# Three score steps on the diagonal instead of four, split projection units, and four smaller moves in a two-layer transformer kernel

## The chip, the cores and the metric

The kernel runs on eight cores of one Trainium2 chip, each of which takes one of the eight sequences of 2048 rows. The cores share nothing but the memory behind their DMAs. The metric is the device time in microseconds of the slowest core. The matrix engine is TensorE (PE in the rows), the vector engine VectorE (DVE), the activation engine ScalarE (ACT), and GpSimd is POOL; SP only issues DMAs.

## What is computed

```python
x = x + LN(attn0(LN(x)))          # layer 0: causal, 16 heads, latent 256, rope part of 32
x = x + LN(ffn0(LN(x)))           # 1024 -> 4096 -> 1024, quantised, with two biases
x = x + LN(attn1(LN(x)))          # layer 1: full attention, 16 heads of 64
x = x + LN(ffn1(LN(x)))           # ternary weights

# attn0
c_q, c_kv = x @ W_DQ, x @ W_DKV
Q = concat([c_q @ W_UQ, rope(c_q @ W_QR)]); K = concat([c_kv @ W_UK, rope(x @ W_KR)])
s = clip(Q @ K.T, -80, 80);  s = where(causal, s, -inf)
out = softmax(s / sqrt(96)) @ (c_kv @ W_UV) @ W_O
```

## The kernel before

Each core's program is written out by hand for every engine, with semaphores between them; the order in which an engine's instructions stand in its function is the order in which it runs them. The change touches five places.

**First attention.** The 16 heads go in pairs j = 0 to 7; heads 2j and 2j+1 lie side by side. A pair has four blocks of 512 queries (qb), and a block has 4qb+4 steps of 128 keys (kc), 40 steps for a pair and 320 in all. In a step TensorE writes the transposed scores of both heads, 128 keys x 512 queries each, into one of two halves of `psA` (`scores`, L850); ScalarE takes the exponential of the 1024 columns into one of ten buffers `pbuf` (L1079); VectorE clamps them (L1004). Four steps later (LAG0 = 4) TensorE multiplies the values by them (`product`, L890), and every second step or at fixed places it sums the denominators with a matrix of ones (`denominators`, L903); the third step of a block's second half is the first such place and takes four steps at once (32 matmuls). TensorE may start the scores of step n only when the exponential of step n-2 has released its half of `psA`. On the diagonal (kc from 4qb) only the queries from `off` on are wanted, so the four last steps of a block have 512, 384, 256 and 128 columns for each head, and VectorE also multiplies a triangle of 128 columns by a mask (L1011). A clamped `pbuf` counts in `v_p`.

Between these steps the projections of the next pair are made, in units of 512 columns: q (L871, emptied by ScalarE, L1087), k (emptied by VectorE, L987), and for the rope part c and s (VectorE, L990, L994, and L996 for their sum `qrot`). `UNIT_AT` says at which of the 40 steps a unit stands. It stands behind the scores and ahead of the product, and all units use the same bank of `psB`, so a unit waits until the one before it has been emptied. SP then copies the results into the operands of the next pair (L714 to L723), which the first scores of the pair wait for.

When a block ends, VectorE copies its sum (L1020) and takes the reciprocal of the denominators (L1025); POOL spreads it by DMA and multiplies.

**Prologue.** Ahead of the attention, 16 tiles of x are loaded (SP), measured (VectorE, L933), normalised (ScalarE, L1046), transposed (TensorE, L293) and copied to `lnT` (VectorE, L301). Projections of 512 rows (`dq`, `dkv`, `kr`, L799) and what is made from them (`rc`, `rs`, `q`, `k`, `v`, L821) stand between the transposes in an order that `JOBS` gives.

**Bias rows.** Between attention and feed-forward of layer 0, VectorE makes both biases integer and writes the matrix rows that carry the second one (L423 to L430) in pass 8 of 16.

**Pair weights.** In the second attention POOL loads the weights of the next pair of heads, `qwb` and `kwb`, in L1836, when the last projection of the pair before is done. They are cut from a 1024 x 1024 matrix of floats, 128 columns for each pair. TensorE projects unit by unit (L1892): units 0 to 3 use `qwb`, 4 to 7 `kwb`.

## Time and profile before

| | |
|---|---|
| three runs, median | 2207.92 us |
| three runs, all | 2207.58, 2207.92, 2413.91 us |
| profiled execution, its own time | 2205.38 us |
| its span, slowest core | 2203.5 us |
| spans of the other cores | 2196.3 to 2202.1 us |
| PE, ACT, DVE, POOL busy in the span | 91%, 61%, 53%, 21% |

The third run is one in which some cores ran at a lower clock; the median is not moved by it. The profile is of core 3. The execution's own time is 1.9 us longer than the span of its slowest core, since it counts from the launch; a change of the span is a change of the time.

### The profile page before, as it was taken

To read this page: it belongs to the slowest core of one execution; us is meant where nothing else is said; L and a number is where in the kernel's file an instruction comes from. 1 tells how busy PE (TensorE), PEld (TensorE's weight loads), DVE (VectorE), ACT (ScalarE), POOL (GpSimd) and SP (SyncE) were. 2 spreads that over 40 slices of the span, in tenths; PEclk is the share of its full clock that TensorE was granted. 3 is DMA by queue.
4 is the path that set the end of the run, shared out by engine and by line. 5 is a ranking of instruction groups with operands and counts; after the bars stand their busy time and mean duration, and the time that the engine had idled before them with its cause. 6 is when DMAs were issued, how large, how long until landed. Compare 5 with 4: busy or idle time off the path is not lost.

```text
span 2203.5 us, 58393 instructions; the slowest of 8 cores (2196.3 to 2203.5 us)
## 1 busy us (share of the span) xinstructions
PE 2008.9 (91%) x21861; PEld 918.2 (42%) x21861; DVE 1157.3 (53%) x1988; ACT 1347.2 (61%) x1423; POOL 468.8 (21%) x825
## 2 busy tenths in 40 slices
PE   4988888887999999998999999999888899999995
PEld 2444444433444444444433333333333344444442
DVE  4677777677852283015355555554355786544213
ACT  2588888845763245004399999999964582036302
POOL 2133323355311130004000000000115661130002
PEclk9999999999999999999999999999998999999998
DMA  9222121341766722220133444433320577622236
GB/s 228 56 57 46 45 50 44 101 148 58 248 215 226 196 73 68 73 72 7 29 92 94 101 105 103 94 92 93 64 68 1 176 226 257 204 76 77 77 106 219
DMA packets 158967, 240.30 MB, mean 109 GB/s; under 512 B 34564, under 2 KB 87204, under 8 KB 158568
## 3 DMA queue, kind: packets, MB, share of 16 engines
q1 hardware_dynamic: 123192, 180.87, 27.5%
q0 software_dynamic: 35504, 55.72, 10.3%
q8 instruction: 182, 2.98, 0.6%
q14 instruction: 89, 0.73, 0.1%
HBM read 183.97 MB, written 41.94 MB: 103 GB/s over the span
## 4 chain that ended last, share of the span: by engine, by line
PE 66%; ACT 14%; issue 8%; DVE 6%; DMA 2%; POOL 2%; ACTq 0%; DVEq 0%; SPq 0%; POOLq 0%
PE psA L1286 13%; PE psA L1328 9%; PE psB L1328 9%; ACT pbuf L2172 7%; PE psB L1286 6%; ACT pbuf L1079 6%; PE psB L1892 6%; PE psA L1941 5%; PE psB L1954 3%; PE psA L850 3%; PE psA L338 2%; PE psB L1966 2%; PE psA L1875 1%; PE psB L1364 1%; PE psA L1364 1%
## 5 line engine op out<-in xcount | busy, mean ns | idle before, releaser
L2172 ACT ACTIVATE pbuf<-psA,negb 128x1024 bf16<-128x1024 f32 x512 | 525.8, 1135 | 9.4 <-PE psA L1941 7.8
L1079 ACT ACTIVATE pbuf<-psA,nb 128x1024 bf16<-128x1024 f32 (+1 forms) x320 | 296.5, 986 | 42.0 <-PE psA L850 40.3
L1286 PE MATMUL psA<-xT,wb 128*128 128x512 bf16 x1408 | 312.7, 379 | 6.0 <-ACT xT L468 3.5
L1328 PE MATMUL psA<-wb,hbuf 128*128 128x512 bf16 x896 | 233.2, 381 | 0.5 <-DVE s_ss L1540 0.5
L1328 PE MATMUL psB<-wb,hbuf 128*128 128x512 bf16 x896 | 232.8, 381 | 0.0
L1941 PE MATMUL psA<-qpair,kpair 64*128 64x512 bf16 x1024 | 200.6, 386 | 18.4 <-ACT pbuf L2172 13.1
L1286 PEld LDWEIGHTS psA<-xT,wb 128*128 128x128 bf16 x1408 | 136.5, 98 | 169.4 <-issue 7.9
L1954 PE MATMUL psB<-pbuf,v_km 128*32 128x512 bf16 x2048 | 195.8, 383 | 0.7 <-ACT pbuf L2172 0.6
L1004 DVE TENSOR_SCALAR pbuf<-pbuf 128x1024 bf16<-128x1024 bf16 (+1 forms) x320 | 135.7, 429 | 83.3 <-ACT pbuf L1079 82.1
L850 PE MATMUL psA<-qA,kA 96*32 96x512 bf16 (+3 forms) x1280 | 125.7, 355 | 44.1 <-ACT pbuf L1079 39.2
L1286 PE MATMUL psB<-xT,wb 128*128 128x512 bf16 x640 | 144.7, 379 | 0.0
L1170 POOL DMA_DIRECT2D wq_scr<-wb x128 | 76.5, 597 | 280.3 <-ACT wb L1420 153.8
L1328 PEld LDWEIGHTS psA<-wb,hbuf 128*128 128x128 bf16 x896 | 87.6, 98 | 107.3 <-issue 2.8
L1328 PEld LDWEIGHTS psB<-wb,hbuf 128*128 128x128 bf16 x896 | 87.7, 98 | 106.3 <-issue 1.1
L890 PE MATMUL psB<-pbuf,v_km 128*32 128x512 bf16 (+3 forms) x1280 | 126.0, 350 | 1.8 <-issue 1.3
L850 PE MATMUL psA<-qB,kB 96*32 96x512 bf16 (+3 forms) x1280 | 125.4, 349 | 0.0
L1581 ACT ACTIVATE hbuf<-hscr 128x1024 bf16<-128x1024 int8 x64 | 67.5, 1055 | 91.0 <-DVE hscr L1516 90.5
L1941 PEld LDWEIGHTS psA<-qpair,kpair 64*128 64x128 bf16 x1024 | 52.6, 93 | 148.9 <-issue 128.1
L1526 DVE TENSOR_TENSOR sqacc<-sqacc,sqd 128x1024 f32<-128x1024 f32 x62 | 75.9, 1225 | 70.7 <-ACT sqd L1588 69.5
L774 POOL DMA_DIRECT2D rB<-rdn x128 | 72.1, 579 | 180.1 <-DVE rdn L1025 176.8
L1966 PEld LDWEIGHTS psB<-pbuf,ones 128*32 128x32 bf16 x4096 | 83.2, 97 | 50.9 <-issue 5.1
L1452 ACT ACTIVATE xT<-psB 128x512 f32<-128x512 f32 x8 | 4.3, 594 | 160.5 <-PE psB L1328 160.5
(272 smaller groups left out, 3157.1 us busy)
## 6 DMA issues: line engine op xcount, KB each, us to landing
wb<-wq_scr SPq DMA_DIRECT2D x144, 256.0 KB, 2.7
wq_scr<-wb POOLq DMA_DIRECT2D x128, 256.0 KB, 4.7
wraw<-w1t SPq DMA_DIRECT2D x32, 512.0 KB, 4.8
wraw<-w2t SPq DMA_DIRECT2D x32, 512.0 KB, 5.0
al_wf<-wupt SPq DMA_DIRECT2D x64, 256.0 KB, 3.0
al_wf<-wdnt SPq DMA_DIRECT2D x64, 256.0 KB, 2.9
wraw<-wupt SPq DMA_DIRECT2D x32, 512.0 KB, 5.0
wraw<-wdnt SPq DMA_DIRECT2D x32, 512.0 KB, 5.0
```

Source lines behind the costliest of these rows:

```text
L850: mm = e.matmul(k.psA[r * 32:(r + 1) * 32, lo + it.off:lo + 512], kk[j % 2][0:96, kc * 128 + r * 32:kc * 128 + (r + 1) * 32], q[j % 2][0:9 ...
L890: mm = e.matmul(pv[q * 32:(q + 1) * 32, it.off:512], k.v0[:, kc * D + j * 128 + q * 32:kc * D + j * 128 + (q + 1) * 32], p[:, hh * 512 + i ...
L1004: c = e.tensor_scalar(p[:, :, it.off:512], p[:, :, it.off:512], 1.0, CL_LO, ALU.min, ALU.max)
L1079: e.activation(k.pbuf[it.e % NP0][:].rearrange("p (h c) -> p h c", c=512)[:, :, it.off:512], slot.rearrange("p (h c) -> p h c", c=512)[:, ...
L1170: e.dma_start(out=f.wq[i], in_=f.wb[i % NW][:]).then_inc(k.s[f"ws{i % NW}"], 16)
L1286: mm = e.matmul(ff_pair(k, hc)[:, th * 512:(th + 1) * 512], f.wb[(p * 64 + 2 * hg + c // 4) % NW][:, (c % 4) * 256 + hx * 128:(c % 4) * 25 ...
L1328: return e.matmul(ff_bank(k, tt), f.hbuf[:, hc * 1024 + tt * 128:hc * 1024 + (tt + 1) * 128], w[:, (hc % 2) * 512:(hc % 2 + 1) * 512], sta ...
L1892: mm = e.matmul(l1_unit(k, j, u)[q * 32:(q + 1) * 32, :], w[:, dc * 128 + q * 32: dc * 128 + (q + 1) * 32], k.lnT1[nq // 2][:, dc * 1024 + ...
L1941: mm = e.matmul(k.psA[:, (n % 2) * 1024 + hh * 512: (n % 2) * 1024 + (hh + 1) * 512], kp[r:r + 64, kc * 128:(kc + 1) * 128], qp[r:r + 64, ...
L1954: mm = e.matmul(k.psB[q * 32:(q + 1) * 32, 0:512], l1_value(k, kc, j * 128 + q * 32, 32), p[:, hh * 512:(hh + 1) * 512], start=(kc == 0), ...
L1966: mm = e.matmul(k.psB[32 * c:32 * c + 32, 512:640], k.ones64[:, 16 - 16 * h:48 - 16 * h], p[:, h * 512 + c * 128:h * 512 + (c + 1) * 128], ...
L2172: e.activation(k.pbuf1[n % NP1][:], k.psA[:, (n % 2) * 1024:(n % 2 + 1) * 1024], AF.Exp, scale=1.0, bias=k.negb[j % 2][:]).then_inc(k.s["a ...
```

## The change

The diagonal of a block takes three steps: key tile d with 512 columns, key tile d+2 with its 256, and key tiles d+1 (384 columns) and d+3 (128 columns) together in one step of 512. A pair then has 36 steps. The mask is applied by one VectorE instruction that clamps below and takes the minimum with the mask, and the rest is clamped as before. A projection unit is split into its two halves of the inner dimension; the halves stand in two steps that follow each other, behind product and denominators. `UNIT_AT` is written anew. `JOBS1` is a second order for the first full round of the prologue, and two measurements of x change their places on VectorE. The second bias is made in the up-projection (hg 12) and waited for in the down-projection. The pair weights are laid out by the host so that each partition reads 1024 floats in a row, `qwb` and `kwb` are loaded as soon as units 3 and 7 are done, each, and unit 4 waits for `kwb` by itself.

```diff
-UNIT_AT = (("q", 0), ("q", 3), ("q", 6), ("q", 9), ("k", 11), ("k", 13), ("k", 19), ("k", 21),
-           ("c", 23), ("s", 25), ("c", 30), ("s", 32))
+UNIT_AT = (("q", 0), ("q", 3), ("c", 5), ("q", 7), ("s", 9), ("k", 12), ("k", 15), ("k", 18),
+           ("k", 21), ("q", 24), ("c", 26), ("s", 28))
...
-            for kc in range(4 * qb + 4):
-                it = add("e", "a_i", j=j, qb=qb, kc=kc)
+            shapes = [(0, None, ((kc, 0, 0, 512),)) for kc in range(4 * qb)]
+            d = 4 * qb
+            shapes += [(0, (0, 128), ((d, 0, 0, 512),)), (256, (256, 384), ((d + 2, 256, 256, 256),)),
+                       (0, (0, 256), ((d + 1, 128, 128, 384), (d + 3, 0, 384, 128)))]
...
+JOBS1 = (("dq", 0), ("dq", 1), ("rc", 0), ("rs", 0), ("T", 0), ("q", 0), ("k", 0), ("dkv", 0), ("T", 1), ("v", 0),
+         ("v", 1), ("dkv", 1), ("T", 2), ("v", 2), ("v", 3), ("v", 4), ("kr", 0), ("T", 3), ("v", 5), ("v", 6), ("v", 7))
...
-    order += [("dq", 0, 0), ("dq", 0, 1), ("T", 0, 4), ("dkv", 0, 0), ("T", 0, 5), ("dkv", 0, 1), ("T", 0, 6),
-              ("kr", 0, 0), ("T", 0, 7)]
+    order += [("dq", 0, 0), ("T", 0, 4), ("dq", 0, 1), ("T", 0, 5), ("dkv", 0, 0), ("T", 0, 6), ("dkv", 0, 1),
+              ("T", 0, 7), ("kr", 0, 0)]
...
     for it in items:
         scores(it)
-        if it.e in units:
-            unit(units[it.e])
         if it.e >= LAG0:
             product(steps[it.e - LAG0])
             for x in l0_ones_at(steps[it.e - LAG0]):
                 denominators(steps[x])
+        for lk in range(2):
+            if it.e - lk in units:
+                unit(units[it.e - lk], lk)
...
+        lo = it.off
+        if it.masked:
+            lo = it.masked[1]
+            d, w = p[:, :, it.masked[0]:lo], lo - it.masked[0]
+            e.scalar_tensor_tensor(d, d, CL_LO, k.mask2[:, 0:w].unsqueeze(1).broadcast_to([128, 2, w]),
+                                   ALU.max, ALU.min).then_inc(k.s["v_p"], 1)
+        c = e.tensor_scalar(p[:, :, lo:512], p[:, :, lo:512], 1.0, CL_LO, ALU.min, ALU.max)
+        c.then_inc(k.s["v_p"], 1)
...
+                if hg == 12 and b == 0:
+                    ff_second_bias(e, k)
...
-            if j:
-                e.wait_ge(k.s["t_f"], 16 * (j - 1) + PLACE[7] + 1)
-            for w, src in ((k.qwb, "qwt"), (k.kwb, "kwt")):
-                e.dma_start(out=w[:].rearrange("p (k m) -> p k m", m=128),
-                            in_=k.h[src][:, j * 128:(j + 1) * 128].rearrange("(k p) m -> p k m", p=128)
-                            ).then_inc(k.s["w_q"], 16)
+            for w, src, u, sem in ((k.qwb, "qwt", 3, "w_q"), (k.kwb, "kwt", 7, "w_k")):
+                if j:
+                    e.wait_ge(k.s["t_f"], 16 * (j - 1) + PLACE[u] + 1)
+                e.dma_start(out=w[:], in_=k.h[src][j * 128:(j + 1) * 128, :]).then_inc(k.s[sem], 16)
```

On TensorE, in the diagonal of the second block of the first pair (qA, qB and kA, kB are the operands of the two heads, `w_uqb` and `w_ukb` the weights of q and k units), the program before reads:

```order
L850 MATMUL psA<-qA_105,kA_107 32x384 x4
L850 MATMUL psA<-qB_106,kB_108 32x384 x4
L871 MATMUL psB<-c_qb,w_uqb 32x512 x8
L890 MATMUL psB<-pbuf_121,v_km 32x512 x4
L850 MATMUL psA<-qA_105,kA_107 32x256 x4
L850 MATMUL psA<-qB_106,kB_108 32x256 x4
L890 MATMUL psB<-pbuf_122,v_km 32x512 x4
L850 MATMUL psA<-qA_105,kA_107 32x128 x4
L850 MATMUL psA<-qB_106,kB_108 32x128 x4
L871 MATMUL psB<-c_kvb,w_ukb 32x512 x8
L890 MATMUL psB<-pbuf_123,v_km 32x512 x4
```

and the changed one, there:

```order
L863 MATMUL psA<-qA_105,kA_107 32x256 x4
L863 MATMUL psA<-qB_106,kB_108 32x256 x4
L904 MATMUL psB<-pbuf_120,v_km 32x512 x4
L883 MATMUL psB<-c_qb,w_uqb 32x512 x4
L863 MATMUL psA<-qA_105,kA_107 32x384 x4
L863 MATMUL psA<-qA_105,kA_107 32x128 x4
L863 MATMUL psA<-qB_106,kB_108 32x384 x4
L863 MATMUL psA<-qB_106,kB_108 32x128 x4
L904 MATMUL psB<-pbuf_121,v_km 32x512 x4
L883 MATMUL psB<-c_qb,w_qrsb 32x512 x4
```

The two narrow steps have become one of 512 columns for each head, and between two steps' scores there is a unit of four matmuls behind the product instead of one of eight ahead of it.

On VectorE, in the first block of the first pair (all of it diagonal), before:

```order
L1004 TENSOR_SCALAR pbuf_116<-pbuf_116 128x1024
L1011 TENSOR_TENSOR pbuf_116<-pbuf_116,s_mask_125 128x2x128
L1004 TENSOR_SCALAR pbuf_117<-pbuf_117 128x2x384
L1011 TENSOR_TENSOR pbuf_117<-pbuf_117,s_mask_125 128x2x128
L1004 TENSOR_SCALAR pbuf_118<-pbuf_118 128x2x256
L1011 TENSOR_TENSOR pbuf_118<-pbuf_118,s_mask_125 128x2x128
L1004 TENSOR_SCALAR pbuf_119<-pbuf_119 128x2x128
L1011 TENSOR_TENSOR pbuf_119<-pbuf_119,s_mask_125 128x2x128
```

and after the change:

```order
L1027 SCALAR_TENSOR_TENSOR pbuf_116<-pbuf_116,s_mask_125 128x2x128
L1029 TENSOR_SCALAR pbuf_116<-pbuf_116 128x2x384
L1027 SCALAR_TENSOR_TENSOR pbuf_117<-pbuf_117,s_mask_125 128x2x128
L1029 TENSOR_SCALAR pbuf_117<-pbuf_117 128x2x128
L1027 SCALAR_TENSOR_TENSOR pbuf_118<-pbuf_118,s_mask_125 128x2x256
L1029 TENSOR_SCALAR pbuf_118<-pbuf_118 128x2x256
```

Eight instructions have become six, and each column is now passed over once instead of the triangles twice.

On TensorE in the prologue (tp_ln is a normalised tile that is transposed, `w_dqb` and `w_krb` weights of projections), from the last transpose of the first half of x on, before:

```order
L799 MATMUL psB<-lnT,w_krb 64x512 x8
L293 MATMUL psB<-s_identB,tp_ln_144 128x128 x8
L799 MATMUL psB<-lnT,w_dqb 128x512 x8
L293 MATMUL psB<-s_identB,tp_ln_143 128x128 x8
L821 MATMUL psA<-c_qb,w_qrb 128x512 x2
L821 MATMUL psA<-c_qb,w_qrsb 128x512 x2
L799 MATMUL psA<-lnT,w_dqb 128x512 x8
```

and after the change:

```order
L293 MATMUL psB<-s_identB,tp_ln_144 128x128 x8
L811 MATMUL psB<-lnT,w_krb 64x512 x8
L811 MATMUL psB<-lnT,w_dqb 128x512 x8
L811 MATMUL psA<-lnT,w_dqb 128x512 x8
L833 MATMUL psA<-c_qb,w_qrb 128x512 x2
L833 MATMUL psA<-c_qb,w_qrsb 128x512 x2
L293 MATMUL psB<-s_identB,tp_ln_143 128x128 x8
```

The two projections and the two rope products now all stand ahead of the transpose of the ninth tile.

## Rows read from the trace of the kernel before

**Rows 1.** Stages: window, length, busy us (instructions) of PE, PEld, DVE, ACT, POOL; PEclk.
```profile
0.00:105.00 105.00, 72.02 (x384) 34.13 (x384) 59.37 (x109) 42.56 (x57) 23.15 (x66) 0.97 0.58 139
105.00:457.00 352.00, 292.95 (x6658) 162.32 (x6659) 251.89 (x576) 308.07 (x348) 110.31 (x155) 0.99 0.26 64
545.00:1041.00 496.00, 483.23 (x2336) 221.42 (x2336) 213.55 (x303) 203.48 (x226) 87.78 (x185) 1.00 0.43 133
```

**Rows 2.** ScalarE busy in the windows of head pairs 3, 6, 7; sum of all eight.
```profile
239.33:283.94 44.61, 38.74 (x44) 1.00 0.20 47
...
373.18:415.68 42.50, 38.39 (x44) 1.00 0.22 49
415.68:455.10 39.42, 36.53 (x40) 1.00 0.55 163
sum 348.72, ACT 308.04; mean ACT 38.50
```

**Rows 3.** ScalarE's exponentials by shape, 106 to 456 us.
```profile
L1079 ACT ACTIVATE pbuf<-psA,nb 128x1024 bf16<-128x1024 f32 x224 | 236.1, 1111 | 40.4 <-PE psA L850 39.2 <-issue 0.9
L1079 ACT ACTIVATE pbuf<-psA,nb 128x768 bf16<-128x768 f32 x32 | 28.8, 900 | 0.0
L1079 ACT ACTIVATE pbuf<-psA,nb 128x512 bf16<-128x512 f32 x32 | 22.3, 697 | 0.7 <-PE psA L850 0.7
...
L1079 ACT ACTIVATE pbuf<-psA,nb 128x256 bf16<-128x256 f32 x32 | 15.4, 482 | 0.9 <-PE psA L850 0.4
```

**Rows 4.** ScalarE in order of time, pair 3: two exponentials behind an idle stretch.
```profile
266.34 2.12 ACT L1079 ACTIVATE pbuf<-psA,nb 128x1024 bf16<-128x1024 f32 x2 [1.29 <-PE psA L850]
```

**Rows 5.** TensorE in order of time: a unit; a step with a burst of denominators.
```profile
248.60 0.62 PE L871 MATMUL psB<-c_qb,w_uqb 128*32 128x512 bf16 x8
249.03 0.40 PE L890 MATMUL psB<-pbuf,v_km 128*32 128x512 bf16 x4
...
433.14 0.40 PE L850 MATMUL psA<-qA,kA 96*32 96x512 bf16 x4 [0.17 <-ACT pbuf L1079]
...
433.79 0.63 PE L903 MATMUL psB<-pbuf,ones 128*32 128x128 bf16 x32
434.47 0.40 PE L850 MATMUL psA<-qA,kA 96*32 96x512 bf16 x4
```

**Rows 6.** VectorE by shape, 106 to 456 us: the mask.
```profile
L1011 DVE TENSOR_TENSOR pbuf<-pbuf,s_mask 128x256 bf16<-128x256 bf16 x128 | 42.5, 332 | 14.1 <-DVE pbuf L1004 0.9
```

**Rows 7.** End of pair 1 in order of time: rope sum, last copy by SP.
```profile
188.21 0.69 DVE L996 TENSOR_TENSOR qrot<-rt,rt 128x512 bf16<-128x512 f32 x1
...
190.19 0.57 SPq L723 DMA_DIRECT2D kA<-krot  x1
```

**Rows 8.** DMA issues: count, size, us to landing.
```profile
kA<-krot SPq DMA_DIRECT2D x7, 128.0 KB, 2.7
```

**Rows 9.** Prologue in order of time.
```profile
44.13 1.29 DVE L933 BATCH_NORM_STATS2 bn<-xin 128x6 f32<-128x512 f32 x2 [3.04 <-DMA xin<-x]
...
47.41 1.24 ACT L1046 ACTIVATE tp_ln<-xin,s_ln_nmr,s_ln_rstd 128x1024 bf16<-128x1024 f32 x1 [5.67 <-POOL s_ln_nmr L759]
...
48.80 3.57 PE L799 MATMUL psB<-lnT,w_dqb 128*128 128x512 bf16 x8 [6.11 <-DVE lnT L301]
...
52.17 1.06 PE L293 MATMUL psB<-s_identB,tp_ln 128*128 128x128 bf16 x8
```

**Rows 10.** Between attention and feed-forward, VectorE at the bias rows.
```profile
502.61 0.17 DVE L423 MEMSET row<- 128x128 bf16 x1
...
505.32 1.27 DVE L375 BATCH_NORM_STATS2 pbn<-psA 128x6 f32<-128x512 f32 x2
```

**Rows 11.** Second attention: POOL issues the last pair's key weights.
```profile
1490.26 0.87 POOL L1836 DMA_DIRECT2D kwb<-kwt  x1 [5.62 <-ACT pbuf L2172]
```

**Rows 12.** Second attention: ScalarE in the windows of head pairs 5 and 6.
```profile
1426.18:1492.88 66.70, 65.93 (x66) 1.00 0.37 97
1492.88:1564.20 71.32, 66.10 (x66) 0.95 0.31 84
```

More of the change, by code:

```diff
@@ L576, in l0_plan @@
     items, counts = [], {"a_i": 0, "v_i": 0}
-    steps = 0
+    steps = made = 0
     def add(kind, sem, **what):
@@ L589, in l0_plan @@
         for qb in range(4):
-            for kc in range(4 * qb + 4):
-                it = add("e", "a_i", j=j, qb=qb, kc=kc)
-                it.e = steps
-                it.first, it.last = kc == 0, kc == 4 * qb + 3
-                it.off = max(0, kc * 128 - qb * 512)
+            shapes = [(0, None, ((kc, 0, 0, 512),)) for kc in range(4 * qb)]
+            d = 4 * qb
+            shapes += [(0, (0, 128), ((d, 0, 0, 512),)), (256, (256, 384), ((d + 2, 256, 256, 256),)),
+                       (0, (0, 256), ((d + 1, 128, 128, 384), (d + 3, 0, 384, 128)))]
+            for x, (off, masked, parts) in enumerate(shapes):
+                it = add("e", "a_i", j=j, qb=qb)
+                it.e, it.x = steps, x
+                it.first, it.last = x == 0, x == len(shapes) - 1
+                it.off, it.masked, it.parts = off, masked, parts
                 it.block = j * 4 + qb
+                made += 2 if masked else 1
+                it.made = made
                 steps += 1
@@ L668, in l0_ones_at @@
 def l0_ones_at(it):
-    kc = it.f["kc"]
-    if kc % 2 == 0 or kc == 1:
-        return []
-    return [it.e - x for x in range(3 if kc == 3 else 1, -1, -1)]
+    if it.x >= 3 and it.x % 2:
+        return list(range(it.e - (3 if it.x == 3 else 1), it.e + 1))
+    return list(range(it.e - (it.x if it.x < 3 else 0), it.e + 1)) if it.last else []
 def den_spread(dst, src, c):
@@ L840, in scores @@
         slot_free(it)
-        j, qb, kc = it.f["j"], it.f["qb"], it.f["kc"]
-        if kc == 0 and (j == 0 or qb == 0):
+        j, qb = it.f["j"], it.f["qb"]
+        if it.first and (j == 0 or qb == 0):
             e.wait_ge(*l0_heads_done(k, j, qb))
@@ L887, in product @@
         pv = k.psB[:, (it.block % 2) * 512:(it.block % 2 + 1) * 512]
-        for q in range(4):
-            hh = q // 2
-            mm = e.matmul(pv[q * 32:(q + 1) * 32, it.off:512],
-                          k.v0[:, kc * D + j * 128 + q * 32:kc * D + j * 128 + (q + 1) * 32],
-                          p[:, hh * 512 + it.off:(hh + 1) * 512], start=it.first, stop=it.last)
+        for kc, col, query, w in it.parts:
+            for q in range(4):
+                lo = q // 2 * 512 + col
+                mm = e.matmul(pv[q * 32:(q + 1) * 32, query:query + w],
+                              k.v0[:, kc * D + j * 128 + q * 32:kc * D + j * 128 + (q + 1) * 32],
+                              p[:, lo:lo + w], start=it.first, stop=it.last and kc == 4 * it.f["qb"] + 3)
         mm.then_inc(k.s["t_pv"], 1)
@@ L899, in denominators @@
         p = k.pbuf[it.e % NP0]
-        diag = it.f["kc"] - 4 * it.f["qb"]
         for h in range(2):
-            for c in range(max(diag, 0), 4):
-                mm = e.matmul(k.psB[32 * c:32 * c + 32, 1024:1152], k.ones64[:, 16 - 16 * h:48 - 16 * h],
-                              p[:, h * 512 + c * 128:h * 512 + (c + 1) * 128],
-                              start=it.first and h == 0, stop=h == 1 and diag == c)
+            for kc, col, query, w in it.parts:
+                for c in range(query // 128, 4):
+                    lo = h * 512 + col + c * 128 - query
+                    mm = e.matmul(k.psB[32 * c:32 * c + 32, 1024:1152], k.ones64[:, 16 - 16 * h:48 - 16 * h],
+                                  p[:, lo:lo + 128], start=it.first and h == 0,
+                                  stop=h == 1 and kc == 4 * it.f["qb"] + (0, 1, 1, 3)[c])
         mm.then_inc(k.s["t_on0"], 1)
@@ L1029, in l0_vector @@
         clamp(it)
+        if it.e in units:
+            unit(units[it.e])
         if it.e >= LAG0 and steps[it.e - LAG0].last:
@@ L1033, in l0_vector @@
             norm(done, 1)
-        if it.e + 1 in units:
-            unit(units[it.e + 1])
     for part in range(2):
@@ L1081, in l0_scalar @@
                          scale=EXP_SCALE, bias=k.nb80[:]).then_inc(k.s["a_i"], 1)
-            u = units.get(it.e)
+            u = units.get(it.e - 1)
             if u is not None and u.kind == "q":
@@ L2295 @@
         b2=f32(inputs["L0_ffn_b2"]), identF=identF,
[L2296 to L2297 removed]
+        qwt=pairs(f32(inputs["L1_attn_q_w"]).T),
+        kwt=pairs(f32(inputs["L1_attn_k_w"]).T),
         vwt=np.ascontiguousarray(f32(inputs["L1_attn_v_w"]).T),
```

99 lines of the change are left out of this document (48 added, 51 removed), and 2 rows, old and new, of the table SEMS.

## The prediction

> **What bounds the kernel now.** I read the profile by stages first. TensorE is busy 483 of 496 us in the first feed-forward, where the change adds one VectorE group only; in the first attention it is busy 293 of 352 us, ScalarE 308 [rows 1]. So this stage belongs to ScalarE with gaps. The next view is ScalarE alone, pair by pair: the eight pairs last 348.7 us, ScalarE works 308.0 of them and is idle 40.7; a pair like the fourth takes 44.6 us with 38.7 busy, the seventh (no rope units) 42.5, the last (no units at all) 39.4 with 2.9 idle [rows 2]. The idle time stands ahead of exponentials and is ended by TensorE's scores: 39.2 us before the 1024-column ones, 40.3 in all [rows 3]. The reader should see that units are the larger part of the gaps (5.9 us with twelve, 2.9 with none) and that the narrow steps are the rest.
>
> Then the order of time. Two exponentials of 1024 columns behind each other take 2.12 us, so the period is 2.12 - 1.11 = 1.01 us; the idle stretch ahead of them, 1.29 us, follows the narrow end of a block and a unit's wait [rows 4]. TensorE's side of a step: scores and product are issued in 0.65 us (433.14 to 433.79), the burst of 32 denominators in 0.68, eight matmuls of a unit in 0.43 (248.60 to 249.03), and TensorE needs about 0.17 us from the end of an exponential to its next matmul [rows 5]. The step with the burst is 1.33 us long, and the pair in which it stands shows few gaps. So a TensorE step may be about 1.2 to 1.3 us before ScalarE feels it. A usual odd step has half a burst, 0.34: 0.99 us; with a whole unit 1.42, too long; with half a unit 1.20, just within.
>
> **The change part by part.**
>
> *Diagonal in three steps.* A block's four exponentials last 1111 + 900 + 697 + 482 = 3190 ns, the three new ones 1111 + 697 + 1111 = 2919 [rows 3]. That is 0.27 us for 32 blocks, 8.7 us of ScalarE, which bounds here, so it counts whole. Columns, and so TensorE's work, stay the same. The difference is what one instruction costs beside its columns. The Trainium skill ("VectorE: DVE Perf Modes", section "The TRN2 errata — SBUF-src ops pay a fixed extra latency per instruction") gives ScalarE 172 cycles at 1.2 GHz on top of the columns for a PSUM source, 0.14 us, which makes 4.6 us of the 8.7 and a time 4 us later than mine; the shapes in this trace have 0.27 between them.
>
> *Gaps of the narrow steps.* An exponential of 256 columns (0.48 us) is over before TensorE has put out the next full scores and its product (0.65) [rows 3, 5]. The last pair has nothing but this and loses 2.9 us [rows 2]. With widths 1024, 512, 1024 only one step of 0.70 is left in a block, its neighbours are full, and its own scores are half as long. I keep 1.0 of the 2.9.
>
> *Units in halves.* Pairs 0 to 5 have twelve units each. Three losses go: the 0.43 us in one step, the position between scores and product, and the wait for the bank, since a unit and its successor now stand two to three steps apart with the emptying behind the first clamp that follows. What stays late: at steps 10 and 28 a half unit meets the burst of 32, 0.65 + 0.68 + 0.21 = 1.54 us, about 0.3 lost at each; steps 0, 12 and 21 have half a burst and a half unit, 1.20, some 0.05 each; one 20-matmul burst with a half at step 6, 0.1. That is 0.9 of unit losses in a pair, with 1.0 from above 1.9 idle for 5.9 before. Pairs 0 to 5 get 1.9, pair 6 1.3, pair 7 1.0: together 13.7 for 40.7 before, a gain of 27.0.
>
> *Handing over a pair.* The last s unit stands 8 steps before the pair's end both times, but now as halves in steps 28 and 29, and one of the eight steps is short. VectorE empties it behind step 28's exponential. In the trace the rope sum starts at 188.21, SP issues the last copy at 190.19, and it lands 2.7 us later [rows 7, 8]: 4.7 us from the start of the sum. From the exponential of step 28 the sum starts about 1.3 us on, so 6.0 us; the scores of the next pair want it after steps 29 to 34, 5 x 1.01 + 0.70 = 5.8. That is level. Only three of the seven hand-overs wait for a fresh sum; I charge 0.3 us to each, 1 us. Behind these copies on SP stand only the next pair's.
>
> *VectorE.* Eight instructions for an all-diagonal block become six. The fused one has no row; the nearest is the mask multiply, 128x256 in 0.33 us [rows 6]. As quick as that per column it would be 0.33 and, at 512 columns, 0.33 to 0.69 (the rope sum of 512 columns, also with two inputs, takes 0.69 [rows 7]). A pair of heads sums 31.5 us of VectorE in 44.6 (252 by 8) [rows 1]; at the upper end it stays at 31, at the lower it falls to 29, and the pair now lasts 39 to 40. With products four steps behind, both are hidden; if this cover is gone, each clamp that is late by more than 1.5 us holds a product, and the scores queued behind it. I take nothing.
>
> So the stage gains 8.7 + 27.0 - 1 = 34.7 us; I take 34, for the small delays not listed.
>
> *Prologue.* TensorE waits 6.11 us for tile 7, does one projection in 3.57 us and only at 52.17 transposes tile 8, whose normalised rows were ready at 47.41 + 1.24 = 48.65 [rows 9]. VectorE had stood for x since 41 and began its measurement at 44.13; tile 7's copy was queued behind that wait. Now tile 7 is copied first and both projections and the rope products run in the wait, so tile 8 can go at 48.9: 3.3 us. The second projection and the two products also leave the part behind it, where TensorE is busy 72 of 105 us [rows 1], so half of that may show. Sum 4.5; ends are 0, where x itself is late, and 6.
>
> *Bias.* From 502.61 to 505.32 VectorE does six small things [rows 10]; only the first bias (0.15) stays. TensorE and ScalarE wait for VectorE in turns here, and the second half of its next input comes late anyway: 1.5 us, ends 0 and 2.6. In the up-projection the 2.6 us fall into a stage where VectorE works 213.6 of 496 us [rows 1]. The added wait of TensorE at the down-projection, ahead of the matmul with the bias row and all behind it, is met four of the sixteen passes (hg) earlier.
>
> *Pair weights.* The last `kwb` is issued 5.62 us behind the instruction before it on POOL [rows 11], and TensorE waits for both loads. The window of pair 6 is 71.3 us long for 66.7 of pair 5, with ScalarE busy 66 us in both and a granted clock of 0.95 for 1.00 [rows 12]. So 4.6 us go, whether the gap on POOL stays or not: `kwb` is needed only at unit 4, some 12 us later. POOL's wait for unit 3 is new; behind it stand `kwb` and the bound of the next pair, which waited for unit 7 before too. 4.6 us, ends 3 and 5.
>
> Sum: 34 + 4.5 + 1.5 + 4.6 = 44.6 us. The profiled execution took 2205.4 us, so 2160.8; it lies 2.5 under the median of the runs, 2207.9, against which I give **2163 us**.
>
> **The rivals.** *A: the gaps move to TensorE.* TensorE works 293 us in a stage that is to last 314; half units come in 24 of 36 steps, and the short steps leave no play. For it: a step of 1.20 us has next to no margin. Against: the last pair runs near ScalarE's pace through its burst. Then idle time falls only from 40.7 to 27, the stage gains 21.4, and the time is 2176.
>
> *B: the sides bring little.* x is late on the slowest core and the bias time was covered, so 6 us of the sum go; with late hand-overs, 1 us at each of seven in place of 1 in all, 6 more. 2175 with both.
>
> *C: slower.* The fused instruction has no fast form with its broadcast mask. VectorE's 31 us of a pair contain twelve of them; it becomes the bound from where twelve exceed the spare 39.5 - 27 = 12.5 us, 1.0 us each, and the kernel loses from (44.6 - 27) / 12 = 1.5 us each. At 1.8 us, over five times the mask's 0.33 [rows 6], a pair lasts 48.6, 4 us longer: the stage loses 32, the sides bring back 11, 2229. The rope product's 0.69 for 512 columns speaks against it.
>
> *D: more than I count.* The idle time falls to 8 us and the prologue brings 6: 2155.
>
> *E: a part does nothing.* The gap on POOL could come ahead of a `qwb` instead: with that late by 5.6 us nothing is won there, 2168, inside the range.
>
> **How the numbers follow.** The forecast, 2163 give or take 7, gets 0.50, A 0.13, B 0.11, D 0.18, E 0.04, C 0.04. Two per cent is 44 us, about what a measurement of this kernel tells from no change, and the border, 2163.8, runs through the forecast: faster is 0.55 of it and D, 0.46; slower by as much is most of C, 0.03; the rest, 0.51, is within. The range takes in A, B, D and E with a few us around them and leaves out C: 2149 to 2181.
>
> **What would show it.** Right: ScalarE's idle time before exponentials at 12 to 16 us; pairs of 39 to 40 us; no stall in pair 6 of the second attention; first exponential 4 us earlier; the bn_stats behind pass 8 follow at once. Wrong: TensorE waits for clamps, or the fused instruction above 0.7 us; copies of `qrot` landing behind the last exponential of a pair; idle stretches of 0.5 us at many steps and not only at 10 and 28.

## The result, and the profile after

The changed kernel takes 2173.53 us (median of 2173.45, 2173.53 and 2248.01) where the kernel before takes 2207.92: a ratio of 0.9841, 95% interval [0.9813, 0.9870]. The gain is 34.4 us; 44.9 were predicted. The time is inside the range, above the 2170 that "2163 give or take 7" reaches. The largest term, the idle time of the first attention, was put too high, the gain of the second attention did not hang on the edit that it was ascribed to, and a cost at the end was missing. In some executions some cores ran at a lower clock; the ratios leave these executions out, and where few are left their intervals are wide, so that the comparisons below rest on stage lengths in the profiled executions.

Where the time went, as the median of the eight cores (the least and the greatest core are 3 to 4 us apart in the first attention; in the second 5.2 us before and 0.4 after, in the last stage 0.1, elsewhere 1 to 3):

| stretch | before | after | change | predicted |
|---|---|---|---|---|
| measurement of tile 8 to first exponential | 62.2 | 58.8 | -3.4 | -4.5 |
| first to last exponential, first attention | 347.2 | 322.4 | -24.8 | -34 |
| to the first up-projection | 86.6 | 85.4 | -1.2 | -1.5 |
| first feed-forward | 553.0 | 553.3 | +0.3 | 0 |
| second attention | 534.0 | 528.7 | -5.3 | -4.6 |
| to the second up-projection | 99.1 | 98.3 | -0.8 | 0 |
| second feed-forward to the end | 475.9 | 478.4 | +2.5 | 0 |

The stages of the slowest core, 5, stand beside those of [rows 1] (window, length, then busy us of PE, PEld, DVE, ACT, POOL):

```profile
0.00:105.40 105.40, 72.81 (x400) 34.75 (x404) 59.90 (x109) 42.45 (x57) 23.16 (x66) 0.97 0.58 142
105.40:430.60 325.20, 285.22 (x6628) 166.15 (x6622) 245.68 (x508) 301.49 (x316) 110.12 (x155) 0.99 0.28 66
517.00:1013.00 496.00, 483.29 (x2337) 221.85 (x2336) 215.02 (x306) 204.19 (x226) 86.16 (x183) 1.00 0.43 133
```

ScalarE's exponentials by shape in the second of these windows; they answer to [rows 3]:

```profile
L1098 ACT ACTIVATE pbuf<-psA,nb 128x1024 bf16<-128x1024 f32 x256 | 272.0, 1115 | 24.2 <-PE psA L863 21.6 <-PE psB L918 0.7 <-issue 0.4
L1098 ACT ACTIVATE pbuf<-psA,nb 128x512 bf16<-128x512 f32 x32 | 22.0, 686 | 1.2 <-PE psA L863 0.6
L1106 ACT ACTIVATE qA<-psB 128x512 bf16<-128x512 f32 x28 | 16.6, 593 | 0.0
```

Their busy time fell from 236.1 + 28.8 + 22.3 + 15.4 = 302.6 us to 294.0: 8.6 us, where 8.7 were forecast. The idle time ahead of them fell from 42.0 to 25.4 us, by 16.6, where 27.0 were forecast. So the whole miss of this stage is in the idle time. What TensorE, which has to end it, waits for on core 5 in this window (engine, line, what was waited for: us, times, longest):

```profile
PE psA L863 <- ACT pbuf L1098: 12.9, 43, 0.8
PE psB L883 <- ACT qA L1106: 11.8, 18, 0.9
PE psB L883 <- DVE rt L1009: 2.5, 7, 0.4
```

The first row is TensorE ahead of ScalarE, as it should be. In the second, TensorE stands before a unit because ScalarE has not yet emptied the q unit before it. In the kernel before, this wait came to 1.3 us on this core, and most of the waiting at units was for VectorE:

```profile
PE psB L871 <- DVE kA L987: 7.6, 12, 1.2
PE psB L871 <- DVE rt L990: 2.9, 6, 0.6
PE psB L871 <- ACT qA L1087: 1.3, 7, 0.2
```

The wait for the bank has not gone, it has changed the engine. In order of time, in pair 3, at the c unit of step 26 behind the q unit of step 24 (ScalarE first, then TensorE):

```profile
255.44 1.11 ACT L1098 ACTIVATE pbuf<-psA,nb 128x1024 bf16<-128x1024 f32 x1
256.45 0.59 ACT L1106 ACTIVATE qA<-psB 128x512 bf16<-128x512 f32 x1
256.93 1.12 ACT L1098 ACTIVATE pbuf<-psA,nb 128x1024 bf16<-128x1024 f32 x1
258.31 1.11 ACT L1098 ACTIVATE pbuf<-psA,nb 128x1024 bf16<-128x1024 f32 x1 [0.27 <-PE psA L863]
```

```profile
255.31 0.40 PE L883 MATMUL psB<-c_qb,w_uqb 128*32 128x512 bf16 x4
...
255.97 0.40 PE L904 MATMUL psB<-pbuf,v_km 128*32 128x512 bf16 x4
257.19 0.54 PE L883 MATMUL psB<-c_qb,w_qrb 128*32 128x512 bf16 x4 [0.82 <-ACT qA L1106]
257.46 0.48 PE L863 MATMUL psA<-qA,kA 96*32 96x512 bf16 x4
```

The second half of the q unit is issued at 255.31. ScalarE empties it from 256.45 to 257.04, behind the exponential of step 25. The half of the c unit behind it and the scores queued behind that half start at 257.19 and 257.46, and the exponential of step 27 starts 1.38 us after the one of step 26, where 1.01 is the period.

### The profile page after: what moved, and what is told of

The parts are those of the page before. It is cut to its first block, busy times and chain, and to the rows that moved or that the text cites. A ratio compares the mean times of both kernels' runs of the same rounds, so it can differ in the third digit from the quotient of the medians.

```text
span 2171.8 us, 58056 instructions; the slowest of 8 cores (2167.3 to 2171.8 us)
## 1 busy us (share of the span) xinstructions
PE 1996.5 (92%) x21861; PEld 921.4 (42%) x21861; DVE 1152.9 (53%) x1924; ACT 1341.3 (62%) x1391; POOL 462.7 (21%) x825
## 4 chain that ended last, share of the span: by engine, by line
PE 70%; ACT 13%; issue 7%; DVE 4%; POOL 2%; DMA 2%; ACTq 0%; SPq 0%; DVEq 0%; POOLq 0%
PE psA L1305 13%; PE psA L1348 9%; PE psB L1348 9%; ACT pbuf L2192 8%; PE psB L1305 6%; PE psB L1912 5%; PE psA L863 5%; PE psA L1961 5%; ACT pbuf L1098 3%; PE psB L1974 3%; PE psA L338 2%; PE psB L1986 2%; PE psB L883 2%; PE psB L904 2%; PE psA L1895 1%
## 5 line engine op out<-in xcount | busy, mean ns | idle before, releaser
L1098 ACT ACTIVATE pbuf<-psA,nb 128x1024 bf16<-128x1024 f32 (+1 forms) x288 | 291.5, 1067 | 25.4 <-PE psA L863 22.2
L1029 DVE TENSOR_SCALAR pbuf<-pbuf 128x1024 bf16<-128x1024 bf16 (+3 forms) x288 | 123.2, 437 | 39.8 <-ACT pbuf L1098 38.1
L863 PE MATMUL psA<-qA,kA 96*32 96x512 bf16 (+3 forms) x1280 | 120.0, 353 | 20.4 <-ACT pbuf L1098 12.9
L1348 PEld LDWEIGHTS psB<-wb,hbuf 128*128 128x128 bf16 x896 | 87.7, 98 | 105.5
L904 PE MATMUL psB<-pbuf,v_km 128*32 128x512 bf16 (+3 forms) x1280 | 121.1, 350 | 3.4 <-issue 2.0
L863 PE MATMUL psA<-qB,kB 96*32 96x512 bf16 (+3 forms) x1280 | 119.5, 348 | 1.6 <-issue 1.6
```

What stands on the lines that cost most here:

```text
L863: mm = e.matmul(k.psA[r * 32:(r + 1) * 32, lo:lo + w], kk[j % 2][0:96, kc * 128 + r * 32:kc * 128 + (r + 1) * 32], q[j % 2][0:96, qb * 512 ...
L904: mm = e.matmul(pv[q * 32:(q + 1) * 32, query:query + w], k.v0[:, kc * D + j * 128 + q * 32:kc * D + j * 128 + (q + 1) * 32], p[:, lo:lo + ...
L1029: c = e.tensor_scalar(p[:, :, lo:512], p[:, :, lo:512], 1.0, CL_LO, ALU.min, ALU.max)
L1098: e.activation(k.pbuf[it.e % NP0][:].rearrange("p (h c) -> p h c", c=512)[:, :, it.off:512], slot.rearrange("p (h c) -> p h c", c=512)[:, ...
L1348: return e.matmul(ff_bank(k, tt), f.hbuf[:, hc * 1024 + tt * 128:hc * 1024 + (tt + 1) * 128], w[:, (hc % 2) * 512:(hc % 2 + 1) * 512], sta ...
```

## Experiments on the first attention

All are edits of the changed kernel, timed against the kernel before; the stage is the stretch from first to last exponential, 347.2 us before and 322.4 after. Four kernels of the next section leave this stage as it is in the changed kernel and take 321.1, 321.8, 322.8 and 323.6 us in it, so a difference of one or two microseconds says nothing here.

**Units apart, and even diagonals.** Three kernels.

```diff
-UNIT_AT = (("q", 0), ("q", 3), ("c", 5), ("q", 7), ("s", 9), ("k", 12), ("k", 15), ("k", 18),
-           ("k", 21), ("q", 24), ("c", 26), ("s", 28))
+UNIT_AT = (("q", 0), ("q", 3), ("q", 7), ("c", 11), ("s", 13), ("k", 15), ("k", 18), ("k", 20),
+           ("q", 22), ("k", 25), ("c", 27), ("s", 29))
```

> The changed kernel with other places for the twelve side units of a pair, so that the step that follows a q unit by two is free: q 0, 3, 7, then c 11, s 13, k 15, 18, 20, q 22, k 25, c 27, s 29. Theory one: in the changed kernel the c and s units at steps 5, 9 and 26 stand two steps behind a q unit, whose emptying ScalarE does only after the exponential of the step after it, and TensorE stands there with the next scores behind it (18 waits of 11.8 us together); this costs 1.0 to 1.5 us in each of the pairs 0 to 5, so the first attention goes from 322.5 to 313 to 317 us (median of the cores) and TensorE's wait for qA at the units falls from 11.8 us to under 2. Rival: TensorE has too much work in these pairs (busy 285 of 325 us), whatever the places; then the attention stays within 2 us of 322.5 and the wait turns up under another name.

Measured: 346.9 us, the whole gain of the stage lost; ratio 0.9962 [0.9947, 0.9977]. The wait that the theory named is gone from TensorE's list, and steps 5, 9 and 26 last 1.00 to 1.01 us in place of 1.25, 1.25 and 1.41. But new and longer waits came in its place, on core 5:

```profile
PE psB L883 <- DVE kA L1006: 16.8, 20, 1.2
PE psA L863 <- ACT pbuf L1098: 14.3, 51, 0.6
PE psA L863 <- DMA kA<-krot: 8.4, 4, 2.8
```

The same queueing now stands behind VectorE, which empties k units: k 18, k 20 and q 22 are two steps apart. And the last s unit, one step later than in the changed kernel, makes the scores of the next pair wait for its copies: step 35 lasts 2.79 us and not 1.01. So the theory named a true wait, but too narrowly, and its number for the whole was wrong in sign. Neither is the rival right, which had the stage within 2 us.

```diff
-            shapes += [(0, (0, 128), ((d, 0, 0, 512),)), (256, (256, 384), ((d + 2, 256, 256, 256),)),
-                       (0, (0, 256), ((d + 1, 128, 128, 384), (d + 3, 0, 384, 128)))]
+            shapes += [(0, (0, 128), ((d, 0, 0, 512),)), (128, (128, 256), ((d + 1, 128, 128, 384),)),
+                       (128, (128, 384), ((d + 3, 128, 384, 128), (d + 2, 256, 256, 256)))]
...
```

Two flags that mark the last matmul of a sum move with it.

> The changed kernel with the three diagonal steps cut as 1024, 768 and 768 columns (tile d+1 alone, tiles d+2 and d+3 together) and no longer 1024, 512 and 1024. Theory one: the 512-column step takes 1.03 us from its start to the next start where 0.6 to 0.68 of exponential stand, since the scores of the next step but one can start only when the exponential before it has ended and take 0.9 us with their hand-overs; with 768 columns the exponential (0.9 us) covers them. Gain 0.25 to 0.35 us for each of the 32 diagonals where nothing else holds the step: the attention goes from 322.5 to 312 to 316 us. Rival: these steps are bound by TensorE's products and denominators, which stay the same; then the attention stays within 2 us.

Measured: 321.3 us, ratio 0.9852 [0.9833, 0.9872]: within 2 us, as the rival had it. Steps 19 and 20 together last 1.81 us and not 2.04, steps 34 and 35 2.09 and not 2.05, steps 1 and 2 2.04 and not 2.05. The two shapes are not told apart, and the gain of 0.25 to 0.35 us at each of 32 diagonals is not there.

> Both edits, units apart and diagonals of 1024, 768 and 768 columns. Theory one (two separate waits): the gains add up, the attention takes 304 to 310 us and the kernel 2155 to 2160. Rival (TensorE's work is the limit underneath): the sum comes out at less than two thirds of the two gains.

Measured: 343.2 us, 2199.1 us, ratio 0.9963 [0.9948, 0.9978]. There was no sum of gains to test; the kernel behaves as units apart does.

**Whole or half, old places or new.** The next kernel became the most telling one.

```diff
         scores(it)
+        if it.e in units:
+            for lk in range(2):
+                unit(units[it.e], lk)
         if it.e >= LAG0:
             product(steps[it.e - LAG0])
...
-        for lk in range(2):
-            if it.e - lk in units:
-                unit(units[it.e - lk], lk)
```

with `UNIT_AT` = q 0, 3, 5, 8, k 10, 12, 16, 18, c 20, s 22, c 27, s 29, and the emptyings on ScalarE and VectorE one step earlier, as before.

> The changed kernel, but each side unit whole again (eight matmuls in one step, ahead of the product), at the places of the kernel before scaled to 36 steps, with ScalarE and VectorE emptying where they did before. It tells what the three-step diagonals do alone. By the prediction's sum the halves behind the product take 27.0 minus 13.7 us of idle time away from the first attention, of which the trace of the changed kernel still shows about 25: so the halves are worth some 10 to 15 us and this kernel's attention takes 332 to 340 us. Rival: the halves brought nothing, since new waits took what they freed; then it takes 320 to 325 us.

Measured: 315.7 us, less than with the halves; 2169.55 us, ratio 0.9824 [0.9807, 0.9840]. That is below what either side expected: the halves with their places did not just bring nothing, they cost 6.7 us. That called for the other two corners: whole units at the changed kernel's places, and halves at these.

> Whole units ahead of the product, emptied one step earlier, at the twelve places of the changed kernel (q 0, 3, c 5, q 7, s 9, k 12, 15, 18, 21, q 24, c 26, s 28). With the halves at these places the first attention takes 322.4 us, with whole units at the old ones 315.7. Theory two: what costs is that a half unit is complete, and so emptied, a step later, so that a unit two steps behind a q unit waits for ScalarE and takes the scores behind it along; whole units are emptied before that, so at the same places the attention takes 311 to 317 us. Rival: the places are the worse part (the unit at 12 and those behind the bursts of denominators); then it takes 319 to 324.

Measured: 314.3 us, 2167.2 us, ratio 0.9824 [0.9807, 0.9841]. Theory two holds.

> Half units behind the product, emptied a step later, at the places where whole units gave 315.7 us (q 0, 3, 5, 8, k 10, 12, 16, 18, c 20, s 22, c 27, s 29). Theory two: pairs of units two steps apart (3 and 5, 8 and 10, 10 and 12, 16 and 18, 18 and 20, 20 and 22, 27 and 29) now wait for each other's emptying; at 0.3 to 0.6 us each this gives 325 to 340 us. Rival, halves are as good as whole units and only the places count: 313 to 318.

Measured: 340.2 us, 2193.77 us, ratio 0.9950 [0.9921, 0.9979]. Theory two holds again, at the upper end of its 325 to 340.

| stage, us | old places, 36 steps | places of the changed kernel |
|---|---|---|
| whole units ahead of the product, emptied a step earlier | 315.7 | 314.3 |
| half units behind the product, emptied a step later | 340.2 | 322.4 |

Read down a column, halving costs 24.5 or 8.1 us; read along a row, the new places save 17.8 us with halves and 1.4, which is within the scatter, with whole units. The new places mostly repair what the halves break. The rows differ in three things at once: the split, the position behind the product, and the later emptying. None was tried alone; what ties the 8.1 us to the emptying are TensorE's waits, below. Of the 24.8 us that the stage gained, the three-step diagonal accounts for 31.5, with whole units, their places scaled to 36 steps and the mask in one operation, and the halves with their places take 6.7 back.

The idle time ahead of exponentials with whole units at the new places, core 5, and TensorE's waits there:

```profile
L1098 ACT ACTIVATE pbuf<-psA,nb 128x1024 bf16<-128x1024 f32 x256 | 270.4, 1114 | 17.1 <-PE psA L863 15.8 <-PE psB L918 0.5 <-issue 0.2
L1098 ACT ACTIVATE pbuf<-psA,nb 128x512 bf16<-128x512 f32 x32 | 22.0, 687 | 0.1
```

```profile
PE psA L863 <- ACT pbuf L1098: 23.7, 88, 0.8
PE psA L863 <- issue: 2.4, 1, 2.4
PE psB L904 <- DVE pbuf L1029: 1.7, 4, 0.9
```

No row has TensorE waiting for `qA` any more, and the wait of the first kind doubles: TensorE is ahead of ScalarE at 88 steps where it was at 43.

The steps themselves, from the start of one exponential to the next, median over pairs 1 to 5 of all cores (halves at old places as above). A q emptying adds 0.48 to the step behind which it stands; those entries are marked q.

```
step                   1     5     6     7     9    10    12    16    19    22    26    28    31    35   sum
changed kernel       1.05q 1.25  1.31  1.21  1.25  1.31  1.08  1.01  1.03  1.01  1.41  1.28  1.53  1.01  40.31
whole, new places    0.57  1.04  1.09  1.49q 1.11  1.10  1.12  1.01  1.03  1.01  1.04  1.52  1.09  1.01  38.95
whole, old places    0.57  1.47q 1.00  1.00  1.01  1.61  1.46  1.08  0.94  1.03  1.19  1.10  1.14  1.01  39.31
units apart          1.05q 1.00  1.13  1.01  1.00  1.13  1.02  1.01  1.03  2.19  1.01  1.31  1.14  2.79  44.49
whole, third places  0.57  1.04  1.12  1.49q 1.11  1.10  1.01  2.10  0.57  1.73  1.20  1.10  1.03  1.01  40.10
```

In the changed kernel steps 5 to 7, 9, 10 and 26 lose 0.20 to 0.40 each, all at or behind a unit that follows a q unit by two; with the emptying a step earlier at the same places those losses are at most 0.11. The 512-column steps 19 and 34 last 1.03 where 0.57 is possible, in both. Step 31 of the changed kernel loses 0.5 us, whose cause is open.

**A third set of places.** `UNIT_AT` = q 0, 3, 7, k 9, 11, 14, 16, q 18, c 20, s 22, c 27, s 29, whole.

> Whole units at places chosen from the starts of the exponentials: q 0, 3, 7, k 9, 11, 14, 16, q 18, c 20, s 22, c 27, s 29. In the kernel with whole units at the old places steps 10 and 12, where a k unit and 32 or 16 denominators meet, lose 0.6 and 0.45 us, and the 512-column step 19 loses 0.37, while the 512-column steps 1 and 8, which have the emptying of a q unit beside them, lose nothing. With no unit at 10 or 12 and q units at 7 and 18 the theory gives 1.0 to 1.4 us less in each of the pairs 0 to 6: the attention takes 306 to 309 us, the kernel 2160 to 2163. Rival: TensorE's sum of work is the limit in this stretch, so the loss moves to other steps; then it takes 313 to 317.

Measured: 321.5 us, 2176.25 us, ratio 0.9863 [0.9839, 0.9887]: neither. The predicted steps did what was said (10 and 12 fell to 1.10 and 1.01, and 19, with a q emptying ahead of it, to 0.57), but step 16 rose to 2.10 and 22 to 1.73. Pair 2 on core 3, VectorE and TensorE:

```profile
199.97 0.67 DVE L1039 COPY acc<-psB 128x512 f32<-128x512 f32 x1
200.57 0.94 DVE L1044 RECIPROCAL rdn<-psB 128x128 f32<-128x128 f32 x1
201.43 0.62 DVE L1006 CAST kA<-psB 128x512 bf16<-128x512 f32 x1
```

```profile
202.20 0.62 PE L883 MATMUL psB<-c_kvb,w_ukb 128*32 128x512 bf16 x8 [0.90 <-DVE kA L1006]
202.63 0.40 PE L904 MATMUL psB<-pbuf,v_km 128*32 128x512 bf16 x4
202.84 0.41 PE L863 MATMUL psA<-qA,kA 96*32 96x512 bf16 x4
```

The k unit of step 14 is emptied only at 201.43, behind the copy and the reciprocal of a finished block on VectorE (0.67 + 0.94 us). The unit of step 16 waits for it, and product and scores wait behind the unit. It is the same mechanism for the third time with a third neighbour: in these kernels a unit two steps behind another was safe only where the engine that empties the first had nothing long queued ahead of it.

## Experiments on the other four edits

**Prologue order undone** (`JOBS` in all rounds, the old first line, the measurements of tiles 8 and 9 at their old positions).

> The changed kernel with the job order and the statistics order of the prologue before. The first exponential of the changed kernel came 58.8 to 60.3 us after the measurement of tile 8, that of the kernel before 61.5 to 62.3. If the order is the cause the time from there goes back to 61.5 to 62.3 and the kernel takes 2.5 us longer (2176); if the arrival of the inputs is, the first exponential stays where it is on most cores.

Measured: 61.9 us from the measurement to the first exponential, 58.8 in the changed kernel: 3.1 us for the order; 2175.97 us. Core 5 of the changed kernel in order of time; it answers to [rows 9]:

```profile
45.82 1.29 DVE L949 BATCH_NORM_STATS2 bn<-xin 128x6 f32<-128x512 f32 x2 [4.78 <-DMA xin<-x]
...
50.60 1.01 PE L293 MATMUL psB<-s_identB,tp_ln 128*128 128x128 bf16 x8 [4.17 <-ACT tp_ln L1065]
```

Tile 8 is transposed 4.78 us after its measurement begins, before it was 52.17 - 44.13 = 8.04: 3.3 us earlier, as the prediction's first half had it. The row also shows TensorE idle for 4.17 us ahead of it: the projections that were moved forward are done and TensorE waits for the normalised rows. The 1.2 us forecast on top aren't there.

**Second bias in the post stage again** (all six operations in pass 8, the waits for 7, 3 and 7 as before).

> The changed kernel with the second bias made inside the first post stage again. If its five VectorE operations stood on the path there, the time from the last exponential of the first attention to the first up-projection grows from 85.3 to 86.5 us (median of the cores) and everything else stays; if not, it stays within 0.4 us. The last stage shows 478.4 us either way if its growth comes from GpSimd's program alone.

Measured: 87.7 us from the last exponential to the first up-projection, 85.4 in the changed kernel (85.1 to 86.0 in its other variants): the edit is worth 2.3 us, more than the 1.5 predicted and inside its ends; 2175.47 us. The kernel before took 86.6 in this stretch, so something else in the change costs about 1 us there; what it is stays open. The last stage stayed at 478.4.

**Pair weights.** First the layout alone, then the waits alone.

```diff
-            for w, src, u, sem in ((k.qwb, "qwt", 3, "w_q"), (k.kwb, "kwt", 7, "w_k")):
-                if j:
-                    e.wait_ge(k.s["t_f"], 16 * (j - 1) + PLACE[u] + 1)
+            if j:
+                e.wait_ge(k.s["t_f"], 16 * (j - 1) + PLACE[7] + 1)
+            for w, src, sem in ((k.qwb, "qwt", "w_q"), (k.kwb, "kwt", "w_k")):
```

> The changed kernel with the pair weights laid out by the host, but both loads again waiting for the last use of the kwb weights, as before. If the 4.7 us of the second attention came from the shorter list of packets (21168 and no longer 35504), the second attention stays at 528.7 us and no 5.6 us gap stands on GpSimd's queue in front of a load of pair 7. If it came from the earlier wait of the qwb load, the attention takes 532 to 534 us. The end of the program: GpSimd has the same number of waits as in the kernel before; if the 2.5 us that the last stage grew by (475.9 to 478.4 us on all cores) hang on where its last instructions stand in its program, this kernel may show 475.9 again; if they hang on the clock or the transfers, 478.4.

Measured: second attention 528.7 us, last stage 477.1; 2175.85 us, ratio 0.9861 [0.9799, 0.9922].

> The changed kernel with the weights of the pairs in the old layout (rows of 256 bytes), but with the new waits, one for each weight. If the shorter packet list is the cause, the second attention takes 532 to 534 us and pair 6 71 us again with the half-clock window in it; if the earlier start of the qwb load is, it stays at 528.7.

Measured: second attention 528.7 us, pair 6 66.5; last stage 477.4; 2178.76 us, ratio 0.9867 [0.9803, 0.9930]. Each expectation named a cause and both kernels kept the whole gain, so a last kernel undid both. It also carried a separate question on VectorE in the first attention.

> Two edits in stages that don't touch: the masked tiles of the first attention with a clamp and then a multiplication by the mask, as in the kernel before, in place of the one fused operation; and the weights of the pairs with both the old layout and the old waits. First attention: the fused operation took 0.41 us for 256 columns and 0.69 to 0.83 for 512, the two others take longer together, with a hand-over of 0.14 between them; if VectorE's lateness is part of the loss, the attention grows by 2 us or more from 322.4; if it has slack, it stays within 1.5. Second attention: either edit alone kept the whole gain (528.7 us); with both undone it goes back to 533 to 535 with 71 to 72 us in pair 6, or else the gain came from something else in the change and it stays at 528.7.

Measured: second attention 528.7 us; 2186.75 us, ratio 0.9893 [0.9810, 0.9975]. ScalarE's windows of pairs 5 and 6 in this kernel, beside [rows 12]:

```profile
1394.40:1461.20 66.80, 65.94 (x65) 1.00 0.38 96
1461.20:1527.70 66.50, 65.71 (x65) 1.00 0.30 88
```

And GpSimd there, with the old layout (35504 packets in its queue, as before) and the old waits:

```profile
1452.04 0.96 POOL L1858 DMA_DIRECT2D qwb<-qwt  x1 [60.91 <-PE psB L1914]
1453.00 0.88 POOL L1858 DMA_DIRECT2D kwb<-kwt  x1
```

The second load follows the first at once; the gap of 5.62 us [rows 11] isn't there. In the kernel before pair 6 takes 69 to 72 us on every core, in the changed kernel and all its twelve variants 66.5. So the gain did not need the pair weights: something else in the change removes the gap without them. Whether they would have removed it by themselves isn't shown, since in the three kernels that go back on them, in whole or in part, the second attention also starts some 30 us earlier than in the kernel before (near 1062 us in this one, at 1091 before). An early start isn't needed either: with units apart it starts at 1088 us, with the new weights, and pair 6 takes 66.5. The test that is missing is the old weights with a late start. In the first attention this kernel takes 324.0 us for 322.4, between the two expectations and hardly outside the scatter.

The fused operation by shape in the changed kernel, core 5:

```profile
L1027 DVE SCALAR_TENSOR_TENSOR pbuf<-pbuf,s_mask 128x256 bf16<-128x256 bf16 x64 | 26.4, 413 | 14.2 <-ACT pbuf L1098 13.5
L1027 DVE SCALAR_TENSOR_TENSOR pbuf<-pbuf,s_mask 128x512 bf16<-128x512 bf16 x31 | 25.6, 825 | 19.9 <-ACT pbuf L1098 19.9
```

The larger one takes 0.69 us in the median and up to 1.76. To take it out brings nothing back, so VectorE's mask isn't where the missing 9 us are.

What the pair weights did do shows at the end of the program. The last stage took 476.0 us with neither edit, 477.1 with the layout, 477.4 with the waits and 478.4 with both, the same to 0.1 us on nearly all cores of each. GpSimd's last operations in the changed kernel, core 3, and VectorE beside them:

```profile
2153.15 0.19 POOL L1229 TENSOR_TENSOR s_rs<-s_rs,s_rr 128x1 f32<-128x1 f32 x1
2153.80 1.27 POOL L1232 TENSOR_SCALAR s_nm<-s_mv,s_rs 128x1 f32<-128x1 f32 x1 [0.46 <-POOL s_rs L1229]
```

```profile
2153.72 0.69 DVE L1496 TENSOR_TENSOR xs<-xs,xT 128x512 f32<-128x512 f32 x1 [1.90 <-ACT hbuf L1515]
2154.33 0.68 DVE L1496 TENSOR_TENSOR xs<-xs,hbuf 128x512 f32<-128x512 f32 x1
```

With neither edit the same GpSimd operation takes 0.26 us:

```profile
2152.01 0.19 POOL L1229 TENSOR_TENSOR s_rs<-s_rs,s_rr 128x1 f32<-128x1 f32 x1
2152.37 0.26 POOL L1232 TENSOR_SCALAR s_nm<-s_mv,s_rs 128x1 f32<-128x1 f32 x1 [0.17 <-POOL s_rs L1229]
```

There VectorE's first addition starts at 2152.59, 0.22 us behind it, and on all eight cores of this kernel, and of the one with the new layout alone, the rows are the same. In the kernels with the new waits it starts 0.3 us late (0.46 in place of 0.17 behind its neighbour), 0.08 us after VectorE began an addition of two tensors, and ends at 2155.07, 0.06 us after VectorE's second addition. That row agrees with what the Trainium skill says ("SBUF — State Buffer", section "SBUF: two separate sides"): a VectorE operation with two SBUF inputs and a GpSimd operation that reads SBUF exclude each other for a whole instruction. Here it was two: the second addition began before the first had ended (2154.33 and 2154.41), and GpSimd's operation outlasted both. Everything behind it is the path to the end, so being late and longer costs 1.3 us. The other 1.1 to 1.2 us are in the closing instruction of GpSimd's program, which takes 6.03 us before, 6.11 with the old layout and 7.25 with the new one. Why GpSimd is 0.3 us late with seven more waits far ahead of it, and why its close is longer with the shorter packet list, is open.

## The prediction, step by step

- *ScalarE bounds the first attention, with gaps ended by TensorE's scores*: right, and it still does after (301.5 of 325.2 us busy).
- *Fewer exponentials, 8.7 us*: 8.6 in busy time. That isn't all a gain of its own: an exponential that starts right behind another overlaps it. Back to back, exponentials of 1024 and 512 columns start 1.01 and 0.57 us apart, which leaves 0.13 us beside the columns, where the durations have 0.27. So where ScalarE never waits, one exponential less for each of 32 blocks would save about 4 us (an estimate from these two periods), and the rest of the 8.6 comes out of idle time. What the stage gained is the sum, 25.2 us of busy and idle time.
- *Idle time 40.7 to 13.7, a gain of 27.0*: wrong, 16.6 (42.0 to 25.4 by the rows above). The step that failed is "Units in halves". It said that the loss from the position between scores and product and the wait for the bank would go, "since a unit and its successor now stand two to three steps apart with the emptying behind the first clamp that follows". That reads VectorE's side only. On ScalarE the emptying moves a step back too, behind a whole exponential, and two steps are then too few. The four corners show it: halving costs 8.1 us at the same places. Two errors offset each other in the stage. By the prediction's own terms the diagonal brings 8.7 + 8 x 1.9 = 23.9 us and the halves the other 11.8 of the idle time; measured, the diagonal brought 31.5 with whole units and the halves with their places took 6.7. That the stage came within 9.2 us of its forecast is in part luck. The losses named at steps 10 and 28 are there in size (0.30 and 0.27 for 0.3), but step 10 stands behind a unit that waits as well, so its loss needn't be the burst's.
- *Narrow steps keep 1.0 of 2.9 us a pair*: about right, 0.45 at each of the 512-column steps 19 and 34; the other two are covered by a q emptying.
- *Handing over, 0.3 us at three pairs*: about right, less than 0.6 us in all: step 35 lasts 1.46 us in the median of the cores behind pair 1, 1.12 behind pair 5 and 1.01 elsewhere. Units apart showed how near the edge it is: one step later costs 1.8 us in the median.
- *VectorE, nothing*: right in effect. The fused instruction took 0.41 us for 256 columns as against the 0.33 expected, and for 512 0.69 in the median and 0.83 in the mean, the upper end and beyond. The prediction had named more than 0.7 us as a sign of being wrong; it came, and to undo the fusing brought nothing.
- *Prologue 4.5*: 3.1. The first part (3.3) was right; "half of that may show" was not.
- *Bias 1.5*: 2.3 by the undone edit, of which the stretch as a whole shows 1.2.
- *Pair weights 4.6*: the stage gained 5.3, but the gain stays with this edit undone. The row was read as a wait that the edit shortens, and the gap is gone without it. What the edit did was cost 2.4 us at the end, a term that the sum lacked.
- *The rivals*: A had the idle time at 27 us, and came nearest in that, for a reason close to its own: TensorE is late, though by waiting in its queue and not by its work. Its time, 2176, is 2.5 us off. B's 2175 is nearer still, by luck: the bias did bring time, and the hand-overs did not cost 7. C's VectorE did not come.

By the table at the top, against the sum of 44.6: the attention is short by 9.2 us, the prologue by 1.1, the stage behind the attention and the first feed-forward by 0.3 each, and the end adds 2.5; the second attention gives back 0.7 and the stage behind it 0.8. That is 11.9, and the stretches gain 32.7 us. The measurement of tile 8, where the table begins, comes 1.0 us later in the changed kernel's profile (at 43.1 for 42.1 us in the median of the cores), which leaves 31.7; the two profiled executions are 2205.38 - 2173.53 = 31.9 us apart. The gain between the medians of the runs is 34.4 because the kernel before was profiled in an execution 2.5 us under its median and the changed kernel in one at its median. So 2.5 us of the gain lie in no stage of the table.

## What to carry to other kernels

When work is moved a step later on one engine, follow its result to every engine that empties or copies it, and ask in whose queue the emptying stands and what is ahead of it there; a buffer that only one unit can use turns that into a stop for everything behind the next unit. Change the split and the places of such work one at a time: here the new places saved 17.8 us with the split and 1.4 without, and the two kernels with whole units, 2167.2 and 2169.55 us (0.9824 of the kernel before, both), were the fastest of all. A gap in a trace that "must" belong to a load isn't explained until undoing the edit brings it back.

## What the runs showed of the hardware beyond that

A lone GpSimd operation of one column took 0.26 us or 1.27 us, by whether it started 0.2 us before or 0.08 us after an addition of two tensors on VectorE, and this decided 1.0 us of the kernel's time on all eight cores alike. The combined maximum and minimum with a second tensor (bf16) took 0.41 us for 256 columns and 0.69 in the median for 512, 1.1 ns a column, where the plain product with the mask took 0.33 for 256 with its fixed part [rows 6] and 0.46 for 512 (mean on core 3, in the kernel with two operations); fused it still is no slower than two operations, 322.4 for 324.0 us in the stage.
